# Three projection banks, a shared bank for transposed t and values, a first unit in halves, and late scalings and sums on VectorE

**Trace summary.** How to read it: one execution, slowest core, us unless ns; L and a number is a source line. 1 busy time by engine, 2 the same in 40 slices (tenths; PEclk the granted TensorE clock), 3 DMA queues, 4 the chain that set the end, 5 groups by cost and what they waited for, 6 DMA issues and landing times.

```text
span 162.3 us, 3207 instructions
## 1 busy us (share of the span) xinstructions
PE 135.9 (84%) x913; PEld 115.0 (71%) x913; DVE 131.9 (81%) x365; ACT 134.3 (83%) x395; POOL 131.6 (81%) x199
## 2 busy tenths in 40 slices
PE   0157895996899996999999999999999999999500
PEld 0055784895587966979879788799788778777500
DVE  0968999999999999999999989899998499730600
ACT  4357999878979895998999489989969979899970
POOL 4358899889898917498899979879988899989893
PEclk9999999599999999999999999999999999999965
DMA  3699900000000000000002020020402002222606
GB/s 103 153 272 330 275 2 2 4 0 2 0 0 4 0 0 2 6 0 0 0 0 69 0 65 2 4 69 0 129 0 69 0 0 67 69 65 65 194 1 193
DMA packets 18672, 8.98 MB, mean 55 GB/s; under 512 B 1504, under 2 KB 18656, under 8 KB 18656
## 3 DMA queue, kind: packets, MB, share of 16 engines
q1 hardware_dynamic: 18224, 8.79, 18.4%
q10 hardware_dynamic: 432, 0.00, 0.1%
HBM read 4.59 MB, written 4.19 MB: 54 GB/s over the span
## 4 chain that ended last, share of the span: by engine, by line
PE 62%; DVE 24%; POOL 5%; issue 3%; ACT 2%; ACTq 1%; POOLq 1%; DVEq 0%
PE ps_v L641 8%; PE ps_prefix L584 7%; PE ps_r L632 7%; PE ps_r L631 7%; PE ps_k L620 7%; PE ps_k L621 7%; PE ps_z L599 6%; DVE x_raw L391 4%; PE ps_prefix L586 4%; DVE ps_z L448 3%; PE ps_tT L611 3%; PE ps_xT L577 3%; DVE conv_scaled L426 3%; PE ps_z L600 3%; DVE conv L432 2%
## 5 line engine op out<-in xcount | busy, mean ns | idle before, releaser
L288 ACT ACTIVATE xn<-x_all,x_bias,x_r 128x128 f32<-128x128 f32 x64 | 26.2, 485 | 5.9 <-POOL x_bias L187 3.8
L344 ACT ACTIVATE f_normal<-f,out_bias,f_r 128x128 f32<-128x128 f32 x64 | 26.1, 485 | 1.5 <-POOL out_bias L237 1.5
L632 PE MATMUL ps_r<-mixed_T,tsT 128*128 128x128 f32 x128 | 24.7, 275 | 0.0
L631 PE MATMUL ps_r<-mixed_T,tsT 128*128 128x128 f32 x128 | 24.7, 275 | 0.0
L584 PE MATMUL ps_prefix<-prefix_ones,xn_pow 128*128 128x256 f32 x64 | 21.4, 418 | 3.8 <-DVE conv_scaled L426 3.6
L194 POOL TENSOR_TENSOR xn_pow<-xn,pow_token 128x512 f32<-128x512 f32 x16 | 20.3, 1271 | 2.4 <-ACT xn L288 2.4
L599 PE MATMUL ps_z<-pv_T,gelu 128*128 128x128 f32 x128 | 22.1, 277 | 0.0
L631 PEld LDWEIGHTS ps_r<-mixed_T,tsT 128*128 128x128 f32 x128 | 19.8, 192 | 2.4 <-issue 2.4
L249 POOL TENSOR_TENSOR x_all<-x_all,f_normal 128x512 f32<-128x512 f32 x16 | 20.1, 1273 | 0.0
L308 ACT ACTIVATE junk<-ps_z 128x128 f32<-128x128 f32 x64 | 16.8, 280 | 4.0 <-PE ps_z L600 3.7
L599 PEld LDWEIGHTS ps_z<-pv_T,gelu 128*128 128x128 f32 x128 | 19.5, 192 | 0.4 <-issue 0.4
(11 more groups left out here) (85 smaller groups left out, 347.5 us busy)
## 6 DMA issues: line engine op xcount, KB each, us to landing
out_x<-x_all SPq DMA_DIRECT2D x16, 256.0 KB, 2.2
x_all<-in_x SPq DMA_DIRECT2D x7, 512.0 KB, 5.9
x_all<-in_x SPq DMA_DIRECT2D x2, 256.0 KB, 3.6
w_pv<-in_W_proj SPq DMA_DIRECT2D x1, 64.0 KB, 4.6
w_pv<-in_W_v SPq DMA_DIRECT2D x1, 64.0 KB, 4.4
w_rk<-in_W_r SPq DMA_DIRECT2D x1, 64.0 KB, 5.0
w_rk<-in_W_k SPq DMA_DIRECT2D x1, 64.0 KB, 4.1
gamma_row<-in_gamma SPq DMA_DIRECT2D x1, 64.0 KB, 3.0
```

The costliest lines, as they stand in the source:

```text
L288: last = a_.activation(tile(xn[u % D], j), xa(u, j), ACT.Identity, bias=col(x_bias, u, j), scale=col(x_r, u, j))
L344: last = a_.activation(tile(f_normal[u % D], j), tile(f[u % D], j), ACT.Identity, bias=col(out_bias, u, j), scale=col(f_r, u, j))
L631: t_.matmul(tile(ps_r, j), tsT[u % D][:, q, l + 1:l + 1 + P], mixed_T[:, 0, :], start=True, stop=False)
L632: last = t_.matmul(tile(ps_r, j), tsT[u % D][:, q, l:l + P], mixed_T[:, 1, :], start=False, stop=True)
```

**Starting point.**

| what | before |
|---|---|
| median of 3 runs | 165.47 us (165.24 to 165.56) |
| profiled execution | 164.04 us, span 162.3 us |
| PE busy | 135.9 us, 84% |
| VectorE (DVE) busy | 131.9 us, 81% |
| ScalarE (ACT) busy | 134.3 us, 83% |
| GpSimd (POOL) busy | 131.6 us, 81% |
| chain that ended last | PE 62%, DVE 24%, POOL 5%, issue 3%, ACT 2% |

**Reference program.**

```python
# layer 0, on xn = layernorm(x)
out = causal_conv(xn, C * sigmoid(A)**t * B) + D * xn
z   = xn + gelu(out) @ W_proj.T + b_proj
y   = layernorm(z) * gamma + beta
t   = x + layernorm(y)
# layer 1, on tn = layernorm(t), tn_prev = tn shifted by one token
r   = sigmoid((mu_r * tn + (1 - mu_r) * tn_prev) @ W_r.T)
k   = relu((mu_k * tn + (1 - mu_k) * tn_prev) @ W_k.T) ** 2
f   = r * (k @ W_v.T)
return t + layernorm(f)
```

**Patch.** There are now three ps_z banks, and the projection of unit u waits for the residual of unit u-3. To make room, transposed t and the values share one bank, ps_tv: the transposition of unit u waits for the gate of unit u-2, and the values of unit u wait for the copy of the transposed t of unit u+1. The first unit of x is loaded, measured and scaled in two halves, ahead of the powers. VectorE's iteration for units 12 to 15 goes; GpSimd computes these factors too. Scaling t of unit 1 moves from GpSimd to ScalarE. The scaling of f for units 14 and 15 moves from ScalarE to VectorE, and the output's sum for units 11 to 15 from GpSimd to VectorE. TensorE does 28 transpositions of the identity ahead of its first real one and 14 behind the first prefix sum, and it transposes the weights ahead of the first unit. Some small loads change queue or place. The lists of steps of all four engines are put in another order (only parts of TensorE's, the start of VectorE's and the ends are shown).

```diff
-T_ON_POOL = (1, 3, 5, 7, 9, 11, 13)
+T_ON_POOL = (3, 5, 7, 9, 11, 13)
+F_ON_VECTOR = 14
+SUM_ON_VECTOR = 11
...
-        ps_xT, ps_prefix, ps_z0, ps_z1, ps_tT, ps_k, ps_r, ps_v = (
-            pb(n) for n in ("ps_xT", "ps_prefix", "ps_z0", "ps_z1", "ps_tT", "ps_k", "ps_r", "ps_v"))
-        ps_z = [ps_z0, ps_z1]
-
-        x_loaded = [sem(f"x_loaded{i}") for i in range(2 + (UNITS - 2) // 2)]
+        ps_xT, ps_prefix, ps_z0, ps_z1, ps_z2, ps_tv, ps_k, ps_r = (
+            pb(n) for n in ("ps_xT", "ps_prefix", "ps_z0", "ps_z1", "ps_z2", "ps_tv", "ps_k", "ps_r"))
+        ps_z = [ps_z0, ps_z1, ps_z2]
...
+            for h in range(2):
+                sp.dma_start(xa(0, 2 * h, 2).rearrange("p (n c) -> p n c", c=P),
+                             x_dram[:, 2 * h:2 * h + 2, :]).then_inc(x_first[h], 16)
+            load_x(1, 1, x_arrival(1))
...
+            def x_scale_tiles(i, a, b):
+
+                pool.wait_ge(x_moments, i + 1)
+                g_.tensor_tensor(x_r[:, a:b], x_v[:, a:b], neg_half[:, 0:b - a], ALU.pow).then_inc(x_r_done, 1)
+                pool.wait_ge(x_r_done, i + 1)
+                g_.tensor_tensor(x_bias[:, a:b], x_neg[:, a:b], x_r[:, a:b], ALU.mult).then_inc(x_scale, 1)
...
+            x_scale_tiles(0, 0, 2)
+            x_scale_tiles(1, 2, 4)
...
+            def x_first_half(h):
+
+                dve.wait_ge(x_first[h], 16)
+                link(pair_stats(x_raw, 2 * h, xa(0, 2 * h, 2)))
+                v_.tensor_scalar(x_neg[:, 2 * h:2 * h + 2], x_raw[:, 2 * h:2 * h + 2, 1], -1.0, None, ALU.mult)
+                v_.tensor_scalar(x_v[:, 2 * h:2 * h + 2], x_raw[:, 2 * h:2 * h + 2, 2], 1.0 / P, EPS, ALU.mult,
+                                 ALU.add).then_inc(x_moments, 1)
...
-            def x_rsqrt(u, n):
-
-                r, v, sq = cols(x_r, u, n), cols(x_v, u, n), cols(x_sq, u, n)
-                link(x_stats(u + n - 1))
-                link(x_variance(u, n))
-                link(v_.tensor_scalar(r.bitcast(mybir.dt.int32), v.bitcast(mybir.dt.int32), -0.5, 1597463007.0,
-                                      ALU.mult, ALU.add))
-                for _ in range(3):
-                    link(v_.tensor_tensor(sq, r, r, ALU.mult))
-                    link(v_.scalar_tensor_tensor(sq, sq, -0.5, v, ALU.mult, ALU.mult))
-                    link(v_.scalar_tensor_tensor(r, sq, 1.5, r, ALU.add, ALU.mult))
-                v_.tensor_tensor(cols(x_bias, u, n), cols(x_neg, u, n), r, ALU.mult).then_inc(x_newton, 1)
...
+            def scale_f_late(u):
+                dve.wait_ge(f_scale, u + 1)
+                after(dve, out_ready, min(u - D + 1, SUM_ON_VECTOR))
+                after(dve, out_ready_late, u - D + 1 - SUM_ON_VECTOR)
+                for j in range(TILES):
+                    last = v_.tensor_scalar(tile(f_normal[u % D], j), tile(f[u % D], j), col(f_r, u, j), col(out_bias, u, j),
+                                            ALU.mult, ALU.add)
+                last.then_inc(f_scaled_late, 1)
+
+            def add_f_late(u):
+                if u < F_ON_VECTOR:
+                    dve.wait_ge(f_scaled, u + 1)
+                else:
+                    dve.wait_ge(f_scaled_late, u - F_ON_VECTOR + 1)
+                v_.tensor_tensor(xa(u, 0, TILES), xa(u, 0, TILES), f_normal[u % D][:],
+                                 ALU.subtract).then_inc(out_ready_late, 1)
...
+            x_first_half(0)
+            x_first_half(1)
+            powers(0, 8).then_inc(s_powers, 1)
+            x_pooled(1, 1)
...
+            add_f_late(11); gate(14); f_stats_of(14); add_f_late(12); gate(15); f_stats_of(15); scale_f_late(14)
+            add_f_late(13); add_f_late(14); scale_f_late(15); add_f_late(15)
...
+            def keep_busy(n):
+
+                for _ in range(n):
+                    t_.transpose(tile(ps_tv, 0), ident[:], ident[:])
+
+            keep_busy(28)
...
-                after(pe, t_ready, u - 1)
-                for j in range(TILES):
-                    t_.matmul(tile(ps_z[u % 2], j), tile(gelu[u % D], j), pv_T[:, 0, :], start=True, stop=False)
-                    last = t_.matmul(tile(ps_z[u % 2], j), tile(xnT[u % D], j), ident[:], is_transpose=True,
+                after(pe, t_ready, u - 2)
...
+                after(pe, f_ready, u - 1)
+                for j in range(TILES):
+                    last = t_.transpose(tile(ps_tv, j), tile(t_scaled[u % D], j), ident[:])
...
+                pe.wait_ge(tT_copied, min(u + 2, UNITS))
                 pe.wait_ge(k_act_ready, u + 1)
                 after(pe, f_ready, u)
                 for j in range(TILES):
-                    last = t_.matmul(tile(ps_v, j), tile(k_act[u % D], j), pv_T[:, 1, :], start=True, stop=True)
+                    last = t_.matmul(tile(ps_tv, j), tile(k_act[u % D], j), pv_T[:, 1, :], start=True, stop=True)
...
-            transpose_xn(0); centre_bias(); prefix_sum(0); transpose_pv(); transpose_xn(1); prefix_sum(1)
-            project(0); transpose_rk(); transpose_xn(2); prefix_sum(2); project(1); transpose_xn(3); prefix_sum(3)
...
+            centre_bias()
+            transpose_pv(); transpose_xn(0); prefix_sum(0); keep_busy(14); transpose_xn(1); prefix_sum(1)
+            project(0); prefix_sum(2); transpose_xn(2); project(1); transpose_xn(3); prefix_sum(3); project(2)
+            transpose_rk(); transpose_xn(4); prefix_sum(4); project(3); mix_weights(); prefix_sum(5)
...
+            transpose_t(13); gates(12); values(12); keys(13); transpose_t(14); gates(13); values(13); keys(14)
+            transpose_t(15); gates(14); keys(15); values(14); gates(15); values(15)
```

More of the change, by code:

```diff
@@ L65, in sandwich @@
         x_raw = sb("x_raw", UNITS * TILES, 3)
-        x_neg, x_v, x_r, x_sq, x_bias = (sb(n, UNITS * TILES) for n in ("x_neg", "x_v", "x_r", "x_sq", "x_bias"))
+        x_neg, x_v, x_r, x_bias = (sb(n, UNITS * TILES) for n in ("x_neg", "x_v", "x_r", "x_bias"))
         xn, xn_pow, xnT = ring("xn", UW), ring("xn_pow", UW), ring("xnT", UW)
@@ L78, in sandwich @@
         f_ve, f_r, f_mean_r, out_bias = (sb(n, UNITS * TILES) for n in ("f_ve", "f_r", "f_mean_r", "out_bias"))
-        ps_xT, ps_prefix, ps_z0, ps_z1, ps_tT, ps_k, ps_r, ps_v = (
-            pb(n) for n in ("ps_xT", "ps_prefix", "ps_z0", "ps_z1", "ps_tT", "ps_k", "ps_r", "ps_v"))
-        ps_z = [ps_z0, ps_z1]
-        x_loaded = [sem(f"x_loaded{i}") for i in range(2 + (UNITS - 2) // 2)]
+        ps_xT, ps_prefix, ps_z0, ps_z1, ps_z2, ps_tv, ps_k, ps_r = (
+            pb(n) for n in ("ps_xT", "ps_prefix", "ps_z0", "ps_z1", "ps_z2", "ps_tv", "ps_k", "ps_r"))
+        ps_z = [ps_z0, ps_z1, ps_z2]
+        x_first = [sem("x_first0"), sem("x_first1")]
+        x_loaded = [sem(f"x_loaded{i}") for i in range(1, 2 + (UNITS - 2) // 2)]
         s_a, s_mu, s_vecs, s_proj, s_rows, s_pv, s_rk = (sem(n) for n in (
@@ L92, in sandwich @@
             "bias_ready", "pv_ready", "mixed_product", "mixed_ready", "vector_chain"))
-        x_moments, x_r_done, x_scale, x_newton = (sem(n) for n in ("x_moments", "x_r_done", "x_scale", "x_newton"))
+        x_moments, x_r_done, x_scale = (sem(n) for n in ("x_moments", "x_r_done", "x_scale"))
         xn_ready, xn_pow_ready, xT_ready, xT_copied = (sem(n) for n in (
@@ L107, in sandwich @@
             "f_ready", "f_stats", "f_ve_done", "f_r_done", "f_mean_done", "f_scale"))
-        f_scaled, out_ready, stored = sem("f_scaled"), sem("out_ready"), sem("stored")
+        f_scaled, f_scaled_late, out_ready, out_ready_late, stored = (sem(n) for n in (
+            "f_scaled", "f_scaled_late", "out_ready", "out_ready_late", "stored"))
         block = ctx.enter_context(nc.Block())
@@ L132, in x_arrival @@
         def x_arrival(u):
[L134 removed]
+            return x_loaded[0] if u == 1 else x_loaded[u // 2]
         @block.sync
@@ L157, in _ @@
             for u in range(UNITS):
-                sp.wait_ge(out_ready, u + 1)
+                if u < SUM_ON_VECTOR:
+                    sp.wait_ge(out_ready, u + 1)
+                else:
+                    sp.wait_ge(out_ready_late, u - SUM_ON_VECTOR + 1)
                 sp.dma_start(out_dram[:, u * TILES:(u + 1) * TILES, :],
@@ new lines, in _ @@
+            xn_times_pow(8); t_scale_of(2, 2); z_scale_of(4, 2); xn_times_pow(9); x_scale_of(6, 10, 2)
+            scale_t_pool(3); y_scale_of(4, 2); f_scale_of(0, 1); xn_times_pow(10); z_scale_of(6, 2)
+            t_scale_of(4, 2); add_f(0); scale_t_pool(5); y_scale_of(6, 2); f_scale_of(1, 1); xn_times_pow(11)
+            x_scale_of(7, 12, 2); add_f(1); z_scale_of(8, 2); xn_times_pow(12); t_scale_of(6, 2); xn_times_pow(13)
+            y_scale_of(8, 2); f_scale_of(2, 2); scale_t_pool(7); x_scale_of(8, 14, 2); add_f(2); z_scale_of(10, 2)
@@ new lines, in _ @@
+            xn_times_pow(14); t_scale_of(8, 2); xn_times_pow(15); scale_t_pool(9); y_scale_of(10, 2); add_f(3)
+            f_scale_of(4, 2); z_scale_of(12, 2); t_scale_of(10, 2); add_f(4); scale_t_pool(11); y_scale_of(12, 2)
```

(93 more changed lines are left out.)

128 lines of the change are left out of this document (36 added, 92 removed).

**Predicted.** The prediction took the chain as mixed, above all VectorE, up to about 60 us, then almost pure TensorE to 151 us. Start, middle and end summed as 165.5 - 1.5 - 1.5 - 2.1 = 160.4 us, range 156.8 to 164.8.

**After the run.** The edit saved 4.6% of the run time.

The changed kernel takes 156.7 us (median of 4 runs, 156.45 to 158.0), the kernel before 165.36 us beside it (164.16 to 165.56); the ratio is 0.9538, with an interval of 0.9502 to 0.9575. By the medians that is 8.7 us less, and 0.1 us under the low end of the predicted range; by the ratio it is 7.6 us, against the 5.1 us of the prediction (157.8 us, inside the range, on the 165.5 us from which it counted). The profiled execution of the changed kernel took 156.51 us with a span of 154.7 us, 7.6 us less than the span before, and these 7.6 us are what the traces have to explain.

A forecast was written before the change was run, and what follows sets the result against it.

The forecast's parts named there:

- Where the gain must lie: Whole kernel: almost pure TensorE from about 60 to 151 us, no gain there; gain only before 60 us or behind last matmul.
- The middle: VectorE's reciprocal square root, 53.57 to 58.21 us, goes; of these 4.6 us and waits the third bank loosens, 1.5 us gained.
- The start: Halves and repeated transposes: first prefix sum loses some 1.3 us; with weights' transposes ahead and later loads, 1.5 us gained overall.
- The end: Behind the last factors at 156.07 us: VectorE scales in 0.8 us and sums in 0.69, done at 157.6, 2.1 us less.
- The feared loss: Transposed t and values share a bank: TensorE waits 0.4 us in 16 units, 6.4 us added, about 166.8 us; slower chance 0.13.

**Why the prediction was too cautious.**

The prediction was 160.4 us, with a range of 156.8 to 164.8; measured were 156.7 us. By the ratio to the kernel before, which took 164.0 to 165.6 us, the gain is 7.6 us where 5.1 us were forecast, and the two profiles' spans differ by the same 7.6 us. The main cause is that TensorE runs ahead of where it was and, from 36.5 us on, without a stop, where before it met its last wait at 62.2 us. Its last matmul ends 6.5 us earlier (145.97 against 152.47 us): 3.0 us are a lead that it already has at 36.5 us, and 3.5 us are waits that are gone behind that. The remaining 1.1 us lie behind the last matmul.

Two things make the unbroken work possible, and in the new order each was shown to be needed. VectorE puts off its statistics for x of units 12 to 15, and its iteration for them goes to GpSimd: with both put back ahead of the convolution of unit 7, and all else as changed, the kernel took 163.35 us, 6.5 us more, because TensorE waited 4.3 us for that convolution and then ran for a while at a lower granted clock. And the new order needs the third projection bank: with two banks, the shared bank kept and a few of VectorE's steps moved to fit, the kernel took 221.11 us, and eleven projections waited 50.7 us in total for residuals. These costs overlap and do not add up. The two pieces were not shown to be enough one at a time in the old order. There, moving the iteration alone to GpSimd gave 165.85 us: TensorE's wait of 1.58 us for VectorE was gone, but one of 1.59 us for GpSimd took its place. Putting the work off gave 171.9 us, with waits of 2.1 and 4.8 us on ScalarE for factors that came late. What the third bank alone would give the old order was not tested.

**Where the gain must lie** (before 60 us or behind the last matmul): right. From 62 us on TensorE had no wait of half a microsecond to lose before (90.3 of 90.5 us busy), and from 40 to 145 us it has none after.

**The middle, counted at 1.5 us:** this is the step that failed, by its size. The prediction argued that TensorE is nearly full around 55 us, so that of VectorE's 4.6 us of iteration, and of the waits that the third bank loosens, little could reach the end. TensorE was indeed full there (5.00 of 5 us in each stage from 45 to 60 us), but that did not say how close it ran behind VectorE. Waits of 1.22 us for ScalarE and of 0.74 and 1.58 us for VectorE, 3.5 us in all, are gone between 36.5 and 62.2 us, and a part of the lead of 3.0 us at 36.5 us may belong here too. In the new order TensorE runs about 1.4 us behind VectorE at the convolution of unit 7: VectorE's scaling ends at 52.85 us, the prefix product that waits for it starts at 54.25 us. Put back ahead of that convolution, 3.2 us of early statistics alone cost a wait of 1.87 us and brought 158.98 us, and 5.7 us of statistics and iteration cost 4.3 us.

The prediction also left out the granted clock, which was 0.94 from 20 to 30 us and 0.89 from 30 to 40 us before and is 1.00 after: an estimated 0.6 + 1.1 = 1.7 us of TensorE's time. What that is worth in the kernel's time was not shown. Runs of the kernel before whose granted clock was 0.983 to 0.986 in the mean took 164.0 to 164.1 us; with 0.966 to 0.969 some took the same and others 165.0 to 165.3. The Trainium skill, on the page "TensorE: Matmul & The Clock Gate", Part 1, says that the array runs at 1.2 GHz by default and at 2.4 GHz when it is kept busy. The traces agree: in the kernel before a pair of prefix products took 0.85 us at 30.16 us, where the granted clock was 0.50, the lower level, and 0.43 us at 24.41 us, where it was 1.00. The lower level followed waits of TensorE of 2.0 us (before, at 28.7 us) and 4.3 us (with the early work).

**The start, counted at 1.5 us:** the first convolution's end part starts 2.1 us earlier (12.87 against 14.95 us). How much of that reaches the end is open. The first prefix sum lost 1.4 us, where 1.3 us were estimated. For the halves, the other reason given, no gain was seen: with the first unit whole, still ahead of the powers, the ratio to the kernel before was 0.9538 (0.9487 to 0.9588), the same as the change's. What the place ahead of the powers brings was not tested by itself. The transposes of the weights, which the prediction named as a brake, do hold TensorE until their load arrives at 9.76 us, behind which the 1.2 us by which the halves are normalised earlier (7.52 against 8.71 us) are lost. Without the repeated transpositions the profiled span was 1.4 us longer, yet the time came out only 0.4 us higher by the ratios, with overlapping intervals, so what they are worth in time is not settled.

**The end, counted at 2.1 us:** the size was right, partly by luck, for its terms were not. With the late scaling of f and the last five sums alone put back on ScalarE and GpSimd the kernel took 158.69 us, 2.2 us more. But VectorE's scaling took 1.11 us against the estimate of 0.8, and GpSimd's product ahead of it took 0.80 us where it had taken 0.20. So from the last gate to the end it is 8.6 us, only 1.1 us less than the 9.7 us before. This was made good by something the prediction did not see: in the new order with the old end put back that stretch is 10.6 us, as the last factors come 4.3 us behind the gate in place of 3.5. There was more to save than the old trace showed.

**The feared loss, TensorE waiting on the shared bank:** it did not come. The waits that the profile lists for TensorE in the kernel after are these (engine, line, releaser: us in total, times, longest; the first row is the repeated transpositions' wait for the identity at the start):

```profile
PE ps_tv L576 <- POOL centre L187: 2.5, 1, 2.5
PE ps_xT L611 <- DVE conv L439: 1.7, 2, 1.5
PE ps_k L590 <- DMA w_pv<-in_W_v: 1.5, 1, 1.5
PE ps_prefix L618 <- POOL xn_pow L206: 1.0, 2, 0.8
PE ps_k L657 <- ACT tsT L334: 0.8, 1, 0.8
PE ps_z L635 <- ACT gelu L313: 0.6, 1, 0.6
```

None is for a gate. The one for a copy of transposed t is the 0.78 us of the first unit's keys, at 36.48 us, and the keys read that copy in either kernel; the copies and gates of later units fit behind the keys and gates products that stand between.

**What to carry to other kernels.**

Where one engine feeds another, read how far the feeder is ahead, not only how busy the two are: here work of 5.7 us that could wait, put in front of the step that TensorE needed next, cost 6.5 us, while its statistics, put off behind 67 us, made TensorE wait for nothing. A new order can depend wholly on one more buffer (here 221.11 us without it), and work put off in one engine's list can stall another's (here 4.8 us on ScalarE), so move the in-order lists of all engines at once and look for the engine that waits at the head of its list. Price the end of a kernel in the order that it will have, since a new order can change it (here 10.6 us in place of 9.7 from the last gate to the end).

**What the runs showed of the hardware.**

The linked steps of the iteration on VectorE, of 128x16 elements, took 0.17 to 0.32 us, but two of them took 1.2 to 1.3 us. These two fall together with a product on GpSimd. Both lines are from the timelines of the kernel before:

```profile
53.57 1.28 DVE L420 SCALAR_TENSOR_TENSOR x_sq<-x_sq,x_v 128x16 f32<-128x16 f32 x1
```

```profile
53.55 1.27 POOL L194 TENSOR_TENSOR xn_pow<-xn,pow_token 128x512 f32<-128x512 f32 x1
```

With the same iteration put into the new order, the first of these steps ran beside no such product and took 0.18 us. The reverse is in the end of the kernel after, where GpSimd's product of 128x4 took 0.80 us while two sums ran on VectorE until 149.76 us, and 0.20 us with the sums back on GpSimd. The Trainium skill, on the page "SBUF — State Buffer", section "Who interferes with whom", says that a VectorE instruction with two inputs in SBUF contends with a GpSimd instruction that reads SBUF, and that the order of issue decides which of the two is blocked. The first case agrees with that: VectorE's step started 0.02 us behind GpSimd's product and ended 0.03 us behind it (54.85 against 54.82 us). In the second GpSimd's product, started during the first of the two sums, was held even through the second and ended 0.06 us behind it. At the end it cost an estimated 0.6 us on the path.

The row of the granted clock did not show the slow start. In the kernel before it reads 1.00 for 13 to 14 us, in which a pair of the first prefix sum, from 12.91 us, took most of its 0.85 us, as long as a later pair where the row reads 0.50; a pair at 24.41 us took 0.43 us. The first lines are of the stages, the last is from the chain:

```profile
13.00:14.00 1.00, 1.00 (x5) 0.82 (x5) 0.67 (x3) 1.00 (x3) 0.92 (x1) 1.00 1.15 344
30.00:31.00 1.00, 1.00 (x4) 0.82 (x4) 0.98 (x4) 1.00 (x4) 0.87 (x2) 0.50 0.00 0
```

```profile
30.16 0.85 PE ps_prefix L584 x2
```
